# Dense attention on one core: GpSimd, not VectorE, adds up the probabilities

## The chip, the cores and the metric

One core of a Trainium2 chip. The metric is the device time of one execution of the whole program in microseconds (us), the median of several runs. Engines are named as in the profile: PE is TensorE, DVE is VectorE, ACT is ScalarE, POOL is GpSimd, SP issues most of the DMAs.

## What is computed

Two graph layers over 4096 nodes with 512 features. The change is inside the first, a dense attention whose scores are masked by the adjacency matrix:

```
h = relu(layernorm(x))
scores = (h @ Wq.T + bq) @ (key @ Wk.T + bk).T / scale          # 4096 x 4096
adj_scores = where(abs(scores * adj) < 1e-5, -1e9, scores * adj)
prob = softmax(adj_scores, axis=-1)
x = x + (prob @ v) @ Wm.T + bm
```

The second layer, an eight-headed graph attention and a small MLP, is the same code before and after.

## The kernel before

The attention stage works on 16 blocks of 256 queries (`QB`, `BLOCKS`). Scores are held transposed, keys on the partitions and queries along the free axis, so a block is 32 key tiles of 128x256, handled two at a time: 16 pairs (`JP`) of 128x512 float32 in the tile `strip`. For each block b:

- PE (`scores`, L485) makes a pair of score tiles with 24 matmuls in one of four PSUM banks (`SCORE_BANKS`, `RING` = 4). It goes on to pair k+4 when DVE has read pair k (`score_free`).
- DVE (`mask_scores`) multiplies each pair with the adjacency (L547, `product`), ACT turns it into a mark for tiny values (L661, L664), DVE applies the mark and keeps a running minimum (L557, L560, `negate`). GpSimd takes the extreme over the partitions (L692, `top_of`).
- The probabilities phase (`probabilities` on DVE, `exps` on ACT), for each pair k: DVE shifts the scores (L598, `shift`); ACT takes the exponential twice, into float16 as the high half in `prob` (L674) and into the float32 tile `weight` (L677); DVE subtracts the two for the low half (L602, `low`) and adds `weight` into the running sum `mass` (L610 a copy for the first pair, L613 for the others, `add_mass`).
- PE (`outputs`) first sums `mass` over the partitions against a column of ones (L508), then multiplies the halves with the values (L500 to L502), 12 matmuls of 512 columns for each pair.
- DVE (`finish`, L631 to L637) divides by the sums and adds x; GpSimd's queue loads and stores these rows (`move_rows`) and also casts the adjacency for the second layer (`narrow_edges`).

There is one `weight` tile and one `mass` tile. ACT's second exponential of pair k+1 waits until `mass` has taken pair k (`mass_done`) and until the low half of pair k is made (`low_done`). Every engine runs its own queue in program order; semaphores alone tie them. PE's order is scores(0), then for b from 1 to 15 scores(b), outputs(b-1), and at the end outputs(15). So while DVE and ACT make the probabilities of block b, PE is multiplying those of block b-1. For the first block there is nothing to multiply: PE makes four pairs of scores(1) and stops. For the last block PE waits for the whole sum, since L508 stands ahead of the products.

Of the kernel before, what the change touches and what calls it, by code (L numbers as in the profile page):

```python
# [17 lines left out]
ALU = mybir.AluOpType  # L18
# [21 lines left out]
def wait_alone(eng, sem, value, carrier):  # L40

    eng.wait_ge(sem, value)
    eng.sem_inc(carrier, 1)
# [365 lines left out]
def attention(nc, sems, d, psum, g, v, c_all, ht_dram, x1_dram, edge_dram):  # L409
# [3 lines left out]
    T, JP, BLOCKS = 4, 16, NODES // QB  # L413
    SCALE, MARK = 64.0 * UP, 2.0 ** 80
    with ExitStack() as ctx:
# [11 lines left out]
        weight = sb("weight", [P, 2, QB])  # L427
# [4 lines left out]
        mass = sb("mass", [P, 2, QB])  # L432
# [6 lines left out]
        prob_used, total_done, inv_done, res_done = (sem(n) for n in ("prob_used", "total_done", "inv_done", "res_done"))  # L439
# [91 lines left out]
        @block.vector  # L531
        def _(dve):

            dve.sem_inc(score_free, RING)
            for done in (pair_done, low_done, res_done, mass_done):
                dve.sem_inc(done, 1)
            nc.vector.memset(bound[:], MARK * SCALE * 1e-5).then_inc(bound_in, 1)
            nc.vector.memset(ones[:], 1.0).then_inc(ones_in, 1)

            def product(b, kk, j):  # L540

                k, bank, par = kk * RING + j, SCORE_BANKS[j % RING], j % 2
                n = b * JP + k
                dve.wait_ge(scored, n + 1)
                dve.wait_ge(adj_in[par], (b * (JP // 2) + kk * (RING // 2) + j // 2) * 16 + 16)
                for a in range(2):
                    ins = nc.vector.scalar_tensor_tensor(  # L547
                        out=strip[:, k * 2 + a, :], in0=psum[:, bank, a * QB:(a + 1) * QB],
                        scalar=c_all[:, bass.ds(k * 2 + a, 1)], in1=adj[:, par, a, :], op0=ALU.add, op1=ALU.mult)
                ins.then_inc(score_free, 1)  # L550

            def negate(b, k):

                n = b * JP + k
                t = strip[:, bass.ds(k * 2, 2), :]
                dve.wait_ge(mark_done, 1 + n + 1)
                nc.vector.scalar_tensor_tensor(out=t, in0=mark[:], scalar=-MASKED * SCALE, in1=t,  # L557
                                               op0=ALU.min, op1=ALU.subtract).then_inc(pair_done, 1)
                dve.wait_ge(pair_done, 1 + n + 1)
                nc.vector.tensor_tensor(least[:], least[:], t, ALU.min).then_inc(least_done, 1)  # L560

            def mask_scores(b, ended):

                nc.vector.memset(least[:], 3.0e38).then_inc(least_clear, 1)
                wait_alone(dve, least_clear, b + 1, sems.dve)
                product(b, 0, 0)

                def pairs(k0, k1):
                    with dve.Fori(k0, k1) as kk:
                        for j in range(RING):  # L570
                            product(b, kk, j + 1)
                            negate(b, kk * RING + j)

                ROUNDS = JP // RING
                if ended is None:
                    pairs(0, ROUNDS - 1)
                else:
                    pairs(0, 1)
                    finish(ended, 0)
                    pairs(1, ROUNDS - 1)  # L580
                    finish(ended, 1)
                for j in range(RING):
                    if j + 1 < RING:
                        product(b, ROUNDS - 1, j + 1)
                    negate(b, JP - RING + j)

                dve.wait_ge(least_done, b * JP + JP)
                nc.vector.scalar_tensor_tensor(out=least[:, 0, :], in0=least[:, 0, :], scalar=1.0, in1=least[:, 1, :],
                                               op0=ALU.mult, op1=ALU.min).then_inc(halves_done, 1)
                dve.wait_ge(halves_done, b * 2 + 1)  # L590
                nc.vector.tensor_scalar(least[:, 0, :], least[:, 0, :], -1.0, None, ALU.mult).then_inc(halves_done, 1)

            def probabilities(b):
                wait_alone(dve, top_row, b + 1, sems.dve)

                def shift(k):
                    t = strip[:, bass.ds(k * 2, 2), :]
                    nc.vector.tensor_tensor(t, t, least[:, 1:2, :].broadcast_to([P, 2, QB]), ALU.add).then_inc(shifted, 1)  # L598

                def low(k):  # L600
                    dve.wait_ge(weight_done, b * JP + k + 1)
                    nc.vector.tensor_tensor(prob[:, 1, bass.ds(k * 2, 2), :], weight[:], prob[:, 0, bass.ds(k * 2, 2), :],  # L602
                                            ALU.subtract).then_inc(low_done, 1)

                def add_mass(k, first=False):
                    if first:
                        if b is not FIRST:

                            wait_alone(dve, mass_summed, b, sems.dve)
                        nc.vector.tensor_copy(mass[:], weight[:]).then_inc(mass_done, 1)  # L610
                    else:
                        dve.wait_ge(mass_done, 1 + b * JP + k)
                        nc.vector.tensor_tensor(mass[:], mass[:], weight[:], ALU.add).then_inc(mass_done, 1)  # L613

                shift(0)
                shift(1)
                low(0)
                add_mass(0, True)
                with dve.Fori(1, JP - 1) as k:
                    shift(k + 1)  # L620
                    low(k)
                    add_mass(k)
                low(JP - 1)
                add_mass(JP - 1)

            def finish(b, s, banks=OUTPUT_BANKS):

                if s == 0:
                    dve.wait_ge(prob_used, b * JP + JP)
                    for i in range(2):  # L630
                        ins = nc.vector.tensor_copy(total[:, i:i + 1], psum[:, banks[2 + i], 0:1])  # L631
                    ins.then_inc(total_done, 1)
                    dve.wait_ge(total_done, b + 1)
                    nc.vector.reciprocal(inv[:], total[:]).then_inc(inv_done, 1)
                    dve.wait_ge(inv_done, b + 1)
                dve.wait_ge(res_in, (b * 2 + s) * 16 + 16)
                nc.vector.scalar_tensor_tensor(out=res[:], in0=psum[:, banks[s], :], scalar=inv[:, s:s + 1], in1=res[:],  # L637
                                               op0=ALU.mult, op1=ALU.add).then_inc(res_done, 1)

            FIRST = 0  # L640
            mask_scores(0, None)
            probabilities(FIRST)
            mask_scores(1, None)
            probabilities(1)
            with dve.Fori(2, BLOCKS) as b:
                mask_scores(b, b - 2)
                probabilities(b)
            for b, banks in ((BLOCKS - 2, OUTPUT_BANKS), (BLOCKS - 1, SCORE_BANKS)):
                for s in range(2):
                    finish(b, s, banks)  # L650
# [37 lines left out]
        @block.gpsimd  # L688
        def _(pool):
            def top_of(b):  # L690
                wait_alone(pool, halves_done, b * 2 + 2, sems.pool)
                nc.gpsimd.partition_all_reduce(least[:, 1, :], least[:, 0, :], P, RMAX).then_inc(top_row, 1)  # L692

            def move_rows(b):
                for s in range(2):
                    n = b * 2 + s
                    pool.dma_start(res[:], xv[n]).then_inc(res_in, 16)
                    wait_alone(pool, res_done, 1 + n + 1, sems.pool)
                    pool.dma_start(x1v[n], res[:]).then_inc(stored, 16)
                    wait_alone(pool, stored, n * 16 + 16, sems.pool)  # L700

            def narrow_edges(b):

                for n in range(2):
                    rows = bass.ds((b * 2 + n) * P, P)
                    pool.dma_start(edge_dram[rows, :], d["adjT"][rows, :]).then_inc(narrowed, 16)

            narrow_edges(0)
            top_of(0)
            narrow_edges(1)  # L710
            top_of(1)
            with pool.Fori(2, BLOCKS) as b:
                move_rows(b - 2)
                narrow_edges(b)
                top_of(b)
            for b in (BLOCKS - 2, BLOCKS - 1):
                move_rows(b)
            pool.wait_ge(narrowed, 2 * BLOCKS * 16)
# [1022 lines left out]
```

## Time and profile before

| what | us |
|---|---|
| median of 3 runs | 3507.03 |
| lowest and highest run | 3499.03, 3507.72 |
| the profiled execution, its own time | 3497.68 |
| its span | 3495.9 |
| PE busy in the span | 3236.5 |
| DVE busy | 2786.4 |
| ACT busy | 2226.1 |
| POOL busy | 259.2 |

The attention stage lies between about 296 and 1700 us of the span. "Span" is the stretch the trace covers, a little shorter than the time of the execution. A busy share says how long an engine ran instructions, not whether anything waited for it.

### The profile page before, as it was taken

To read this page: it belongs to the slowest core of one execution; us is meant where nothing else is said; L and a number is where in the kernel's file an instruction comes from. 1 tells how busy PE (TensorE), PEld (TensorE's weight loads), DVE (VectorE), ACT (ScalarE), POOL (GpSimd) and SP (SyncE) were. 2 spreads that over 40 slices of the span, in tenths; PEclk is the share of its full clock that TensorE was granted. 3 is DMA by queue.
4 is the path that set the end of the run, shared out by engine and by line. 5 is a ranking of instruction groups with operands and counts; after the bars stand their busy time and mean duration, and the time that the engine had idled before them with its cause. 6 is when DMAs were issued, how large, how long until landed. Compare 5 with 4: busy or idle time off the path is not lost. (4 is left out here: it accounts for less than half of the span.)

```text
span 3495.9 us, 99104 instructions
## 1 busy us (share of the span) xinstructions
PE 3236.5 (93%) x31452; PEld 2562.5 (73%) x31452; DVE 2786.4 (80%) x4254; ACT 2226.1 (64%) x3527; POOL 259.2 (7%) x344
## 2 busy tenths in 40 slices
PE   7988699999999999999679499999999999999777
PEld 4446466666666666665457399999999999999733
DVE  4665888888787788886246599999999999999876
ACT  2453544444444444443124499999999999999654
POOL 0221000000000000000012200000000000000022
PEclk8999899999999999999768799999999999999989
DMA  4444233333333333332110512222233222222133
GB/s 149 150 153 118 69 90 90 90 90 90 90 90 90 92 94 94 95 94 72 59 53 10 175 63 69 72 66 69 66 125 133 66 66 80 84 84 69 59 131 132
DMA packets 205596, 317.41 MB, mean 91 GB/s; under 512 B 12193, under 2 KB 152737, under 8 KB 203233
## 3 DMA queue, kind: packets, MB, share of 16 engines
q1 hardware_dynamic: 195808, 257.93, 22.6%
q0 software_dynamic: 9728, 58.73, 7.0%
q8 instruction: 32, 0.52, 0.1%
q14 instruction: 28, 0.22, 0.0%
HBM read 304.75 MB, written 78.97 MB: 110 GB/s over the span
## 5 line engine op out<-in xcount | busy, mean ns | idle before, releaser
L1242 ACT ACTIVATE gate<-s_row,gate_d 128x512 bf16<-128x512 f32 x2048 | 1258.1, 709 | 23.8 <-DVE upper L1269 22.6
L1371 PE MATMUL psum<-x_parts,upper 128*128 x8192 | 1222.7, 248 | 2.9 <-DVE lower L1273 2.9
L1371 PE MATMUL psum<-x_parts,lower 128*128 x6144 | 914.8, 221 | 0.0
L1371 PEld LDWEIGHTS psum<-x_parts,upper 128*128 128x128 bf16 x8192 | 798.0, 97 | 4.7 <-issue 3.3
L485 PE MATMUL psum<-h_t,g 128*128 128x256 f16 x6144 | 679.5, 274 | 49.7 <-DVE strip L547 34.9
L485 PEld LDWEIGHTS psum<-h_t,g 128*128 x6144 | 603.9, 98 | 125.9 <-issue 50.5
L1269 DVE TENSOR_TENSOR upper<-gate,edges 128x2048 bf16<-128x2048 bf16 x512 | 619.2, 1219 | 44.9 <-PE psum L1371 31.4
L1371 PEld LDWEIGHTS psum<-x_parts,lower 128*128 128x128 bf16 x6144 | 599.8, 98 | 1.8
L1273 DVE TENSOR_TENSOR lower<-edges,upper 128x1536 bf16<-128x1536 bf16 x512 | 485.2, 948 | 0.0
L501 PE MATMUL psum<-v,prob 128*128 (+1 forms) x1024 | 389.1, 380 | 0.0
L502 PE MATMUL psum<-v,prob 128*128 (+1 forms) x1024 | 389.0, 380 | 0.0
L500 PE MATMUL psum<-v,prob 128*128 (+1 forms) x1024 | 389.0, 380 | 0.0
L661 ACT ACTIVATE weight<-strip 128x512 f32 x256 | 161.3, 630 | 342.1 <-DVE strip L547 341.8
L1371 PE MATMUL psum<-x_minus,upper 128*128 x2048 | 332.3, 222 | 0.0
L674 ACT ACTIVATE prob<-strip x256 | 161.0, 629 | 219.9 <-PE psum L502 107.6
L547 DVE SCALAR_TENSOR_TENSOR strip<-psum,c_all,adj 128x256 f32 (+1 forms) x512 | 223.8, 479 | 93.5 <-PE psum L485 71.4
L602 DVE TENSOR_TENSOR prob<-weight,prob 128x512 f32 (+1 forms) x256 | 177.2, 692 | 136.9 <-ACT weight L677 136.9
L677 ACT ACTIVATE weight<-strip 128x512 f32 x256 | 160.3, 626 | 129.3 <-DVE mass L613 118.2
L1371 PE MATMUL psum<-x_parts,edges 128*128 x2048 | 202.2, 222 | 36.2 <-DMA edges<-edge_dram 30.7
L1371 PEld LDWEIGHTS psum<-x_minus,upper 128*128 128x128 bf16 x2048 | 200.0, 98 | 0.0
L598 DVE TENSOR_TENSOR strip<-strip,least 128x512 f32 (+1 forms) x256 | 174.1, 685 | 28.5 <-POOL least L692 28.5
L664 ACT ACTIVATE mark<-weight,bound 128x512 bf16<-128x512 f32 x256 | 184.9, 722 | 8.3
(180 smaller groups left out, 3367.5 us busy)
## 6 DMA issues: line engine op xcount, KB each, us to landing
adj<-adjT SPq DMA_DIRECT2D x256, 256.0 KB, 2.7
edges<-edge_dram SPq DMA_DIRECT2D x64, 1024.0 KB, 5.3
edge_dram<-adjT POOLq DMA_DIRECT2D x32, 1024.0 KB, 11.0
s_row<-srow_dram SPq DMA_DIRECT2D x64, 256.0 KB, 3.2
key_t<-keyT SPq DMA_DIRECT2D x8, 1024.0 KB, 6.0
x_tile<-x SPq DMA_DIRECT2D x32, 256.0 KB, 3.1
value_t<-valueT SPq DMA_DIRECT2D x8, 1024.0 KB, 5.5
ht_dram<-h_stage SPq DMA_DIRECT2D x16, 512.0 KB, 2.9
```

The lines of the kernel that those rows point to most:

```text
L485: last = nc.tensor.matmul(psum[:, bank, a * QB:(a + 1) * QB], key[kh], h_t[:, hh, t, :], start=first, stop=(t == T - 1 and kh == 1))
L500: nc.tensor.matmul(out, high, v[:, 0, jt, :], start=start, stop=False)
L501: nc.tensor.matmul(out, high, v[:, 1, jt, :], start=False, stop=False)
L502: last = nc.tensor.matmul(out, low, v[:, 0, jt, :], start=False, stop=stop)
L547: ins = nc.vector.scalar_tensor_tensor(out=strip[:, k * 2 + a, :], in0=psum[:, bank, a * QB:(a + 1) * QB], scalar=c_all[:, bass.ds(k * 2 + ...
L598: nc.vector.tensor_tensor(t, t, least[:, 1:2, :].broadcast_to([P, 2, QB]), ALU.add).then_inc(shifted, 1)
L602: nc.vector.tensor_tensor(prob[:, 1, bass.ds(k * 2, 2), :], weight[:], prob[:, 0, bass.ds(k * 2, 2), :], ALU.subtract).then_inc(low_done, 1)
L664: nc.scalar.activation(mark[:], weight[:], ACT.Relu, scale=-MARK, bias=bound[:, 0:1]).then_inc(mark_done, 1)
L1242: ins = nc.scalar.activation(gate[:, c % RING, a], s_row[:, h % 2], ACT.Sigmoid, scale=GATE, bias=node["gate_d"][:, t:t + 1, gr * GROUP + h])
L1269: nc.vector.tensor_tensor(upper[:, slot], gate[:, slot], edges[:, t:t + CHUNK, :], ALU.mult).then_inc(above_done, 1)
L1273: nc.vector.tensor_tensor(lower[:, c % RING], edges[:, c * CHUNK:c * CHUNK + BELOW, :], upper[:, c % RING, 0:BELOW], ALU.subtract).then_in ...
L1371: return nc.tensor.matmul(psum[:, h * SUBS + s, cols], stationary, x[:, head, tile:tile + 1].rearrange("p o h q c -> p (o h q c)"), start= ...
```

## The change

`add_mass` leaves DVE. GpSimd gets a function `add_weights` behind `top_of` in each block: it waits for `weight` of each pair and copies it (first pair) or adds it into `mass`. ACT still waits for both `mass_done` and `low_done` ahead of the next second exponential, and the number of `weight` and `mass` tiles stays one each. GpSimd's loads and stores of rows stand behind the sixteen additions of the block before.

```diff
@@ DVE, probabilities(b)
-                shift(0)
-                shift(1)
-                low(0)
-                add_mass(0, True)
-                with dve.Fori(1, JP - 1) as k:
+                shift(0)
+                with dve.Fori(0, JP - 1) as k:
                     shift(k + 1)
                     low(k)
-                    add_mass(k)
                 low(JP - 1)
-                add_mass(JP - 1)
@@ GpSimd
+            def add_weights(b, first_block):
+
+                wait_alone(pool, weight_done, b * JP + 1, sems.pool)
+                if not first_block:
+                    wait_alone(pool, mass_summed, b, sems.pool)
+                nc.gpsimd.tensor_copy(mass[:], weight[:]).then_inc(mass_done, 1)
+                with pool.Fori(1, JP) as k:
+                    pool.wait_ge(weight_done, b * JP + k + 1)
+                    wait_alone(pool, mass_done, 1 + b * JP + k, sems.pool)
+                    nc.gpsimd.tensor_tensor(mass[:], mass[:], weight[:], ALU.add).then_inc(mass_done, 1)
...
             with pool.Fori(2, BLOCKS) as b:
                 move_rows(b - 2)
                 narrow_edges(b)
                 top_of(b)
+                add_weights(b, False)
```

On DVE, in the loop over the blocks from 2 on, this is the loop over the pairs and what follows it (a line with no sign stands in both kernels; line numbers of the loop's own instructions differ, L619 before and L606 now):

```order
 L602 REGISTER_ALU
 L602 TENSOR_TENSOR prob<-weight,prob 128x512
-L612 REGISTER_ALU
-L613 TENSOR_TENSOR mass<-mass,weight 128x512 [waits mass_done]
-L619 REGISTER_ALU
-L619 COMPARE_AND_BRANCH
+L606 REGISTER_ALU
+L606 COMPARE_AND_BRANCH
 L602 TENSOR_TENSOR prob<-weight,prob 128x512 [waits weight_s]
-L613 TENSOR_TENSOR mass<-mass,weight 128x512 [waits mass_done]
```

Two of DVE's three instructions for a pair stay, the shift and the low half. On GpSimd, in the same loop over the blocks, this now stands between the reduction over the partitions (L676 there) and the row transfers of the next block (`weight_s` is the semaphore `weight_done`):

```order
+L676 ISA [waits halves]
+L676 ISA least<-least 128x256
+L42 ISA
+L683 COPY mass<-weight 128x512 [waits weight_s,mass_summed]
+L684 UNCONDITIONAL_BRANCH
+L684 ISA
+L42 REGISTER_ALU [waits weight_s]
+L687 ISA [waits mass_done]
+L687 TENSOR_TENSOR mass<-mass,weight 128x512
+L684 REGISTER_ALU
+L684 COMPARE_AND_BRANCH
```

The copy and the addition moved here from DVE, each behind a wait for ACT's `weight`; the addition has one more queue entry for its own predecessor.

## Rows read from the trace of the kernel before

**Rows 1.** The profile page: the span, and busy time by engine.

```profile
span 3495.9 us, 99104 instructions
...
PE 3236.5 (93%) x31452; PEld 2562.5 (73%) x31452; DVE 2786.4 (80%) x4254; ACT 2226.1 (64%) x3527; POOL 259.2 (7%) x344
```

**Rows 2.** Waits, 340 to 1600 us: total us, times, longest.

```profile
PE psum L485 <- DVE strip L547: 34.9, 1, 34.9
```

**Rows 3.** Timeline of PE, second block's scores: start, length, what, count, idle before.

```profile
383.51 33.79 PE L485 MATMUL psum<-h_t,g 128*128 128x256 f16 x288 [34.89 <-DVE strip L547]
417.14 0.95 PE L508 MATMUL psum<-ones,mass 128*128 128x1 f32 x8
```

**Rows 4.** Timeline of PE, a block in the middle (block 9).

```profile
1048.58 42.08 PE L485 MATMUL psum<-h_t,g 128*128 128x256 f16 x384
1090.50 0.95 PE L508 MATMUL psum<-ones,mass 128*128 128x1 f32 x8
```

**Rows 5.** Timeline of DVE, start of the same block's probabilities phase.

```profile
1096.84 1.29 DVE L598 TENSOR_TENSOR strip<-strip,least 128x512 f32<-128x512 f32 x2 [1.43 <-POOL least L692]
1099.16 0.69 DVE L602 TENSOR_TENSOR prob<-weight,prob 128x512 f16<-128x512 f32 x1 [1.03 <-ACT weight L677]
...
1101.24 0.69 DVE L602 TENSOR_TENSOR prob<-weight,prob 128x512 f32 x1 [0.45 <-ACT weight L677]
1101.85 0.69 DVE L613 TENSOR_TENSOR mass<-mass,weight 128x512 f32<-128x512 f32 x1
```

**Rows 6.** Timeline of ACT, second exponentials of the same stretch.

```profile
1100.34 0.63 ACT L677 ACTIVATE weight<-strip 128x512 f32 x1 [0.69 <-DVE mass L610]
...
1102.68 0.63 ACT L677 ACTIVATE weight<-strip 128x512 f32 x1 [0.81 <-DVE mass L613]
```

**Rows 7.** Groups of POOL by shape, whole span: busy us, mean ns, idle before.

```profile
L395 POOL TENSOR_TENSOR v<-v_sum,v 128x512 f32 x28 | 31.8, 1158 | 42.5 <-ACT v L314 42.5
L873 POOL COPY stage<-fac_parts 128x48 bf16<-128x48 bf16 x8 | 3.2, 395 | 0.0
```

**Rows 8.** Timeline of DVE in the second layer's features, 1938 us.

```profile
1938.23 0.68 DVE L1040 TENSOR_TENSOR words<-words,stage 128x512 f32<-128x512 f32 x1
1938.83 1.62 DVE L1042 TENSOR_TENSOR stage<-words,stage 128x512 f16<-128x512 f32 x1
```

**Rows 9.** Timeline of POOL at the same moment.

```profile
1938.24 1.67 POOL L867 TENSOR_TENSOR stage<-words,stage 128x512 bf16<-128x512 f32 x1
```

**Rows 10.** Timeline of DVE, first block's low halves to the second block's mask phase.

```profile
346.12 0.69 DVE L602 TENSOR_TENSOR prob<-weight,prob 128x512 f16<-128x512 f32 x1 [0.82 <-ACT weight L677]
...
380.41 0.69 DVE L602 TENSOR_TENSOR prob<-weight,prob 128x512 f16<-128x512 f32 x1 [0.81 <-ACT weight L677]
...
382.48 1.66 DVE L547 SCALAR_TENSOR_TENSOR strip<-psum,c_all,adj 128x256 f32<-128x256 f32 x4 [0.23 <-DVE least L564]
385.13 0.69 DVE L557 SCALAR_TENSOR_TENSOR strip<-mark,strip 128x512 bf16 x1 [0.99 <-ACT mark L664]
...
387.29 0.68 DVE L557 SCALAR_TENSOR_TENSOR strip<-mark,strip 128x512 bf16 x1
...
389.40 0.68 DVE L557 SCALAR_TENSOR_TENSOR strip<-mark,strip 128x512 bf16 x1
```

**Rows 11.** Groups of DVE up to 1700 us: the steps of `finish`.

```profile
L637 DVE SCALAR_TENSOR_TENSOR res<-psum,inv,res 128x512 f32<-128x512 f32 x32 | 23.9, 748 | 15.1 <-DMA res<-x 13.0
...
L631 DVE COPY total<-psum 128x1 f32<-128x1 f32 x32 | 3.5, 150 | 37.6 <-PE psum L502 37.6
```

**Rows 12.** Timeline of DVE, last block: last mask, first shift.

```profile
1598.21 0.69 DVE L557 SCALAR_TENSOR_TENSOR strip<-mark,strip 128x512 f32<-128x512 bf16 x1 [0.30 <-ACT mark L664]
...
1601.85 1.29 DVE L598 TENSOR_TENSOR strip<-strip,least 128x512 f32<-128x512 f32 x2 [1.43 <-POOL least L692]
```

**Rows 13.** Timeline of PE at the last block's sums.

```profile
1640.78 1.84 PE L508 MATMUL psum<-ones,mass 128*128 128x1 f32 x8 [2.85 <-DVE mass L613]
```

**Rows 14.** DMA issues of the page: count, KB, us to landing.

```profile
res<-x POOLq DMA_DIRECT2D x32, 256.0 KB, 3.1
```

More of the change, by code:

```diff
@@ L534, in _ @@
             dve.sem_inc(score_free, RING)
-            for done in (pair_done, low_done, res_done, mass_done):
+            for done in (pair_done, low_done, res_done):
                 dve.sem_inc(done, 1)
@@ L603, in low @@
                                             ALU.subtract).then_inc(low_done, 1)
[L605 to L613, printed above, removed]
                 shift(0)
-                shift(1)
-                low(0)
-                add_mass(0, True)
-                with dve.Fori(1, JP - 1) as k:
+                with dve.Fori(0, JP - 1) as k:
                     shift(k + 1)
                     low(k)
-                    add_mass(k)
                 low(JP - 1)
-                add_mass(JP - 1)
             def finish(b, s, banks=OUTPUT_BANKS):
@@ L638, in finish @@
                                                op0=ALU.mult, op1=ALU.add).then_inc(res_done, 1)
-            FIRST = 0
             mask_scores(0, None)
-            probabilities(FIRST)
+            probabilities(0)
             mask_scores(1, None)
@@ L706, in narrow_edges @@
                     pool.dma_start(edge_dram[rows, :], d["adjT"][rows, :]).then_inc(narrowed, 16)
+            pool.sem_inc(mass_done, 1)
             narrow_edges(0)
             top_of(0)
+            add_weights(0, True)
             narrow_edges(1)
             top_of(1)
+            add_weights(1, False)
             with pool.Fori(2, BLOCKS) as b:
```

## The prediction

> **What bounds the kernel now.** I read the page first, then who waits for whom, then the timelines of PE, DVE and ACT over one block, and last every place where GpSimd already does arithmetic. The page gives PE 3236.5 of 3495.9 us, DVE 80% and POOL 7% [rows 1]. That invites the thought that work should move from DVE to GpSimd, but busy shares don't say who waits. The waits do: from 340 to 1600 us PE waits for DVE once, for 34.9 us [rows 2]. It is at the start, where PE has four pairs of the second block's scores and DVE is still in the first block's probabilities [rows 3]. After that PE runs without a gap: its sums start at 417.14 in block 1 and at 1090.50 in block 9 [rows 3, 4], eight blocks in 673.36 us, 84.17 us each. At the end PE waits 2.85 us for the last addition [rows 13]. So DVE's time in the probabilities phase counts in full in two places, the first block and the last. In the 14 blocks between it counts only beyond its slack.
>
> **One pair before.** ACT's second exponential starts at 1100.34 [rows 6]; call that A. The low half starts at A + 0.90, the addition at A + 1.51 and ends at A + 2.20 [rows 5], and the next second exponential starts at 1102.68, 0.14 us behind that end [rows 6]. The circle is exponential, low half, addition, exponential: 2.34 us in this pair, 2.33 in most. The shift lies in the shadow of the exponential. I call this period T.
>
> **What is removed and added.** DVE loses 240 additions of 0.69 us [rows 5] and 16 copies. GpSimd gets them. The trace has 28 GpSimd instructions with two 128x512 float32-sized inputs from SBUF, 1158 ns each [rows 7]; I take 1.16 us for an addition alone. Were the two engines independent, the addition would begin about when the low half does and T would be 0.90 + 1.16 + 0.14 = 2.20, a little shorter than now. So the first question is whether they are independent.
>
> The trace answers it at one moment of the second layer. DVE starts a subtraction with both inputs in SBUF at 1938.23 and ends it at 1938.91; GpSimd starts one at 1938.24 and needs 1.67 us instead of 1.16, until 1939.91. DVE's next one, again with two SBUF inputs, starts at 1938.83 and lasts 1.62 us instead of 0.69, until 1940.45, 0.54 behind GpSimd's end [rows 8, 9]. They did not share; they took turns: DVE, GpSimd, DVE. The Trainium skill says this as a rule (SBUF — State Buffer, section "Who interferes with whom"): a VectorE instruction with two SBUF inputs contends with a GpSimd instruction that reads SBUF, and the second to issue blocks until the first is finished. By the rule T is a sum of the turns, without it 2.20; the trace agrees with it.
>
> Both instructions that DVE keeps are of that kind: the low half reads `weight` and `prob`, the shift reads `strip` and `least`. The low half and the addition wait for the same semaphore, so they meet every time. Two orders are possible, and both are worked out from these rows.
> - DVE first: the low half starts at A + 0.90, and GpSimd's addition ends 1.68 behind its start (1939.91 less 1938.23), at A + 2.58. With 0.14 to 0.16 for the signal T is 2.72 to 2.74.
> - GpSimd first: it starts at about A + 0.86, ends at A + 2.02, and the low half ends 0.54 later, at A + 2.56; ACT waits for that too. T is 2.70.
>
> The queued shift runs behind and ends by A + 3.16, ahead of the next low half at A + T + 0.90, so it costs nothing. I take T = 2.72, 0.39 more than now, though DVE does a third less.
>
> The Trainium skill has another price (GPSIMD Engine Reference, section "Performance versus the Vector engine"): an add of 2048 float32 columns is 1.96 times slower there than on VectorE. An estimate by that is 1.35 us for 512 columns, and T would be 2.9; the 28 instructions of this trace measure 1.16, and the sum keeps to them.
>
> The first pair of a block is a copy on GpSimd. No copy of this size is in the trace: 0.40 us for 48 columns is below it [rows 7], and the two-input 1.16 above. Behind the low half's end at A + 1.59 that gives 0.4 to 1.0 us and the signal, an interval of 2.1 to 2.7; I take 2.45, a little over the middle, because 512 columns are nearer to the second row's size. An error of 0.3 here is worth 16 times that, 5 us.
>
> **First block.** From its first low half at 346.12 to the second block's first product at 382.48 are 36.36 us [rows 10]. New: 2.45 + 14 x 2.72 + 1.46, where 1.46 is the way from the last low half at 380.41 to that product, 2.07 [rows 10], less the last addition's turn of 0.61 (1.51 less 0.90), which is gone from DVE. Sum 42.0. PE restarts 5.6 us later.
>
> **Blocks 2 to 15.** How long is DVE's own circle, if PE is never late? From the first product to the first mask step 2.65; 15 steps of 2.11 (387.29 to 389.40) make 31.65 [rows 10]; `finish` 2 x 0.15 + 2 x 0.75 and a reciprocal, 1.9 in turns [rows 11]; last mask step to first shift 3.64 [rows 12]; first shift to first low half 2.32 [rows 5]; then 2.45 + 14T; then 1.6 to the next product (1.46 and 0.14 for a wait on the emptied tile). Together 46.2 + 14T. It has to stay under PE's 84.17. Before, with T = 2.33 and the copy's 2.08, it was 79.1, and PE set the pace with 5 us of slack. The point where DVE's circle takes over is T = 2.71. At 2.72 it is 84.3, 0.1 us over, 1.5 us in 14 blocks. Each further 0.01 of T costs 2 us over the 14 blocks: this is the steepest term.
>
> **Last block.** First shift at 1601.85 [rows 12], PE's sums at 1640.78 [rows 13]: 38.93. New: 2.32 + 2.45 + 38.1 + 1.68 + 0.15 = 44.7, so 5.8 us more.
>
> **What else moves.** GpSimd's row load now stands behind its last addition, which ends about when the next mask phase begins; `finish` needs it after four pairs, some 10 us later, and such loads land in 3.1 us [rows 14]. At the very end one load starts late, beside PE's last 42 us. The reduction over the partitions and the adjacency cast are issued ahead of the additions as before. All this I cost at nothing; it is covered by those 10 us, and if the cover were gone it would be 3 us a block.
>
> **The sum.** 5.6 + 1.5 + 5.8 = 12.9 us with T = 2.72; 10.8 with 2.70 (no term from the middle blocks); 17.5 with 2.74 (5.9 + 5.5 + 6.1). I take 14. The profiled execution's own time of 3497.68 would become 3511.7 (span 3509.9); it lies 9.4 us below the median of the runs, 3507.03, and I forecast for the median: 3521.
>
> **The rivals.**
> 1. *No contention.* If the meeting in the second layer had another cause, T is 2.20. The first block gains 14 x 0.13 + 0.61, about 2.4 us, less or more by the copy; the middle blocks nothing, as PE paces them; the last about 0. Time 3504.6, no change. For it: only a few meetings in the trace. Against it: both sides were long at once, each by about the other's turn. This is the case that isn't slower, and it decides where T is below 2.65 (first and last block together then cost under 10 us). Chance 0.10.
> 2. *Turns that cost more than two.* If GpSimd's addition takes 1.3 us when its output is also its input, or each hand-over costs 0.1, T is 2.85 to 2.9. DVE's circle is then 2.0 to 2.6 us over PE's, 28 to 37 us in 14 blocks, and the ends cost 7 to 9 us each: 3550 to 3561. Nothing in the rows speaks for it, but the threshold is so near that any underestimate lands here. Chance 0.20.
> 3. *The shift gets in ahead of the addition.* If a waiting shift takes the second turn, T is 2.70 + 0.60, 3.3. The circle is 92.4, 8.2 over, 115 us in the middle and 28 at the ends: 3650. In rows 8 and 9 the waiting GpSimd instruction went ahead of DVE's next one, which speaks against it. Chance 0.07.
>
> **How the numbers follow.** The forecast, T between 2.67 and 2.80, has 0.63; its own range is 3513 to 3535. From below, rival 1 stays out except for its edge; above, rival 2 is mostly taken in and rival 3 left out: 3507 to 3562. A change of 0.3%, 10.5 us, is about what a measurement of this kernel can tell from no change. The forecast lies only a little above that, so a fifth of its chance falls within it, with all of rival 1 but a trace: faster 0.04, same 0.21, slower 0.75.
>
> **What would show it.** In the profile after: PE's first wait for DVE at 40 to 41 us instead of 34.9; its last before the sums at 8 to 9 instead of 2.85; GpSimd's additions at about 1.7 us, or, if it is first, the low halves at about 1.6 and the additions at 1.16; low halves 2.7 us apart in the first block; sums of PE 84.2 to 84.6 us apart in the middle, with a wait of PE at pair four of a block if it is more. I am wrong if the additions last 1.16 and the low halves 0.69 (rival 1), if low halves are 2.85 apart or more (rivals 2 and 3), or if the row loads show up ahead of `finish`.

## The result and the profile after

| | us |
|---|---|
| median after | 3808.89 (3807.22 to 3814.24, 4 runs) |
| median before, same measurement | 3503.03 (3496.3 to 3507.72, 4 runs) |
| ratio | 1.0877 (1.0858 to 1.0896) |
| span of the profiled execution | 3806.6 (before 3495.9) |

The change costs 306 us (3808.89 less 3503.03); the forecast was 14, and 3562 the end of its range. The direction was right, the size more than twenty times too small. The page first, its totals by engine, to be laid beside [rows 1]:

```profile
span 3806.6 us, 100727 instructions
...
PE 3269.5 (86%) x31452; PEld 2575.6 (68%) x31452; DVE 2841.1 (75%) x3998; ACT 2231.9 (59%) x3527; POOL 676.3 (18%) x600
```

DVE has 256 instructions fewer and is busy 55 us longer: an instruction held at SBUF counts as busy. The waits from 340 to 1900 us (total, times, longest), where before there was one wait of PE for DVE [rows 2]:

```profile
PE psum L485 <- DVE strip L547: 291.5, 16, 49.2
...
DVE strip L598 <- POOL least L676: 164.5, 15, 12.6
POOL mass L687 <- issue: 129.9, 15, 9.3
...
DVE strip L547 <- DMA adj<-adjT: 9.9, 2, 9.8
```

PE now waits in every block, 49.2 us in the second (forecast 40 to 41), and 26.56 us ahead of the last sums (forecast 8 to 9). DVE waits 164.5 us for the reduction over the partitions, and GpSimd stands 8.7 us on average ahead of the first addition of a block, 15 times, for nothing the profile names ("issue"). GpSimd's timeline over the last rows of one block and the first of the next shows the reduction (L676) and the copy behind it:

```profile
1126.47 1.51 POOL L687 TENSOR_TENSOR mass<-mass,weight 128x512 f32<-128x512 f32 x1 [1.11 <-ACT weight L661]
...
1161.52 1.17 POOL L701 DMA_DIRECT2D edge_dram<-adjT  x2 [2.89 <-DMA x_dram<-res]
1176.70 1.08 POOL L676 PARTITION_ALL_REDUCE least<-least  x1 [14.01 <-issue]
1180.49 0.61 POOL L683 COPY mass<-weight 128x512 f32<-128x512 f32 x1 [2.71 <-ACT weight L661]
```

and DVE's beside it, where [rows 12] had 1.43 us of waiting:

```profile
1166.54 0.29 DVE L591 TENSOR_SCALAR least<-least 128x256 f32<-128x256 f32 x1
1177.93 1.29 DVE L598 TENSOR_TENSOR strip<-strip,least 128x512 f32<-128x512 f32 x2 [11.10 <-POOL least L676]
```

DVE is done at 1166.83, yet the reduction starts at 1176.70. The instructions of its line in that window (duration min/median/max, first and last start) say what lies between:

```profile
L676 POOLq MODIFY_POOL_CONFIG  x2: 11/11/11, 1167.0 to 1167.0; - x2
L676 POOL PARTITION_ALL_REDUCE least<-least x1: 1082/1082/1082, 1176.7 to 1176.7; - x1
```

and those of the first addition's line, a block earlier, with GpSimd's timeline of the same place:

```profile
L687 POOLq MODIFY_POOL_CONFIG  x2: 11/11/11, 1080.1 to 1080.1; - x2
L687 POOL TENSOR_TENSOR mass<-mass,weight x1: 1253/1253/1253, 1087.1 to 1087.1; 128x512 f32<-128x512 f32 x1
```

```profile
1077.87 0.61 POOL L683 COPY mass<-weight 128x512 f32<-128x512 f32 x1 [2.71 <-ACT weight L661]
...
1087.10 1.25 POOL L687 TENSOR_TENSOR mass<-mass,weight 128x512 f32<-128x512 f32 x1 [8.62 <-issue]
1089.72 1.48 POOL L687 TENSOR_TENSOR mass<-mass,weight 128x512 f32<-128x512 f32 x1 [1.37 <-ACT weight L661]
1092.32 1.73 POOL L687 TENSOR_TENSOR mass<-mass,weight 128x512 f32<-128x512 f32 x1 [1.12 <-ACT weight L661]
```

A pair of `MODIFY_POOL_CONFIG` stands ahead of each: 9.7 us pass behind it before the reduction runs, 7.0 us before the addition. The copy between the two has none. The pair alone doesn't make the gap. In the whole trace the additions' line has one ahead of every addition, and only the first of a block stands still behind it:

```profile
L687 POOLq MODIFY_POOL_CONFIG  x480: 11/11/11, 349.9 to 1953.1; - x160
L687 POOL TENSOR_TENSOR mass<-mass,weight x240: 1252/1733/1792, 357.3 to 1953.2; 128x512 f32<-128x512 f32 x120
```

That gives theory A: the reduction's code and that of `tensor_tensor` aren't resident on GpSimd together; this kernel now changes from one to the other and back in every block, on the path both times. Rival B: the gaps come from GpSimd being held at SBUF or by its DMA work.

The pair itself, DVE, GpSimd and ACT of one moment, answers to [rows 5, 6]:

```profile
1100.78 0.69 DVE L602 TENSOR_TENSOR prob<-weight,prob 128x512 f32 x1 [0.48 <-ACT weight L661]
1101.38 1.76 DVE L598 TENSOR_TENSOR strip<-strip,least 128x512 f32 x1
```

```profile
1100.86 1.74 POOL L687 TENSOR_TENSOR mass<-mass,weight 128x512 f32<-128x512 f32 x1 [1.11 <-ACT weight L661]
```

```profile
1099.89 0.63 ACT L661 ACTIVATE weight<-strip 128x512 f32 x1 [1.36 <-POOL mass L687]
...
1102.74 0.63 ACT L661 ACTIVATE weight<-strip 128x512 f32 x1 [1.36 <-POOL mass L687]
```

Low half, then addition, then shift: the turns are in one of the two orders worked out from [rows 8, 9], DVE first. A pair takes 2.85 us.

### The profile page after: what moved, and what is told of

It reads as the page before. It is cut to its first block and busy times, and to the rows that moved or that the text cites. A ratio compares the mean times of both kernels' runs of the same rounds, so it can differ in the third digit from the quotient of the medians.

```text
span 3806.6 us, 100727 instructions
## 1 busy us (share of the span) xinstructions
PE 3269.5 (86%) x31452; PEld 2575.6 (68%) x31452; DVE 2841.1 (75%) x3998; ACT 2231.9 (59%) x3527; POOL 676.3 (18%) x600
## 2 busy tenths in 40 slices
DMA packets 205596, 317.41 MB, mean 83 GB/s; under 512 B 12192, under 2 KB 152736, under 8 KB 203232
## 5 line engine op out<-in xcount | busy, mean ns | idle before, releaser
L485 PE MATMUL psum<-h_t,g 128*128 128x256 f16 x6144 | 712.4, 281 | 307.0 <-DVE strip L547 292.4
L485 PEld LDWEIGHTS psum<-h_t,g 128*128 x6144 | 617.8, 101 | 402.3 <-issue 312.2
L598 DVE TENSOR_TENSOR strip<-strip,least 128x512 f32 (+1 forms) x256 | 380.1, 1490 | 175.9 <-POOL least L676 175.9
L687 POOL TENSOR_TENSOR mass<-mass,weight 128x512 f32<-128x512 f32 x240 | 402.3, 1676 | 389.8 <-ACT weight L661 251.4
L1226 POOL DMA_DIRECT2D enc_dram<-enc x64 | 34.7, 543 | 1290.7 <-DVE enc L1320 1208.4
```

What stands on the lines that cost most here:

```text
L485: last = nc.tensor.matmul(psum[:, bank, a * QB:(a + 1) * QB], key[kh], h_t[:, hh, t, :], start=first, stop=(t == T - 1 and kh == 1))
L687: nc.gpsimd.tensor_tensor(mass[:], mass[:], weight[:], ALU.add).then_inc(mass_done, 1)
```

## The experiments

All ratios are to the kernel before on the same chip, whose median was 3506.49 us beside e1 to e4, 3499.65 beside e5 to e7 and 3503.45 beside e8c.

**e1_loads_only.** The kernel before, with this on GpSimd behind each reduction:

```diff
+                wait_alone(pool, spare_done, b + 1, sems.pool)
+                nc.gpsimd.tensor_tensor(spare[:, 0:1], spare[:, 1:2], spare[:, 2:3], ALU.add).then_inc(spare_done, 1)
```

> The kernel before, with the additions left on VectorE, and one GpSimd tensor_tensor on a single column behind the reduction of each block (it adds constants that nobody reads). Theory A, code loading: GpSimd's reduction over the partitions and its tensor_tensor cannot be resident together, and every change from one to the other takes 8.6 to 9.9 us, the gaps seen in the profile after. Then this column alone makes each reduction of blocks 1 to 15 start some 9.4 us late; VectorE's circle goes from 79.1 to 88.5 us against TensorE's 84.17, 4.3 us in each of 14 blocks, and 9 us at the last: 60 + 9, 3572 us against 3503, with as many waits of VectorE for GpSimd at about 11 us. Rival B, the whole loss comes from VectorE and GpSimd taking turns at SBUF, and the gaps are GpSimd being held back by VectorE or by its DMA work: one column takes no turn worth naming, 3503 us, reductions start 0.2 us behind the last of `least`.

Measured 3590.59 us, ratio 1.0242 (1.0220 to 1.0263). One unread column in each block costs 2.4%. Its lines in the profile, first its own, then GpSimd's reduction:

```profile
L699 POOLq MODIFY_POOL_CONFIG  x32: 98/98/98, 344.1 to 1694.4; - x32
L699 POOL TENSOR_TENSOR spare<-spare x16: 182/183/682, 350.8 to 1701.2; 128x1 f32<-128x1 f32 x16
```

```profile
1150.36 1.08 POOL L694 PARTITION_ALL_REDUCE least<-least  x1 [13.97 <-issue]
1158.12 0.18 POOL L699 TENSOR_TENSOR spare<-spare 128x1 f32<-128x1 f32 x1 [6.68 <-issue]
```

B is out as the cause of the gaps: one column takes no turn worth naming, and both gaps are there. The loss is 84 us (3590.59 less 3506.49) where 69 were expected; between the two profiled executions it is 93 (spans 3589.3 and 3495.9). The waits (87.0 us for DVE ahead of L487 instead of 34.9, and 12.5 instead of 2.85 at the end) make 62 of these 93. Most of the rest is in the matmuls: the 288 behind a stall take 33.0 to 34.5 us here, those of an unbroken block 31.6 (three quarters of the 42.08 in [rows 4]), some 2 us more in each of 13 blocks. Around the stall that ends at 1102.47, in ten-us windows from 1085 to 1115, the granted clock is 1.00 (2.4 GHz), 0.85 with the stall in it, and 0.98.

**e2_turns_only.** The changed kernel without the reduction over the partitions:

```diff
-                nc.gpsimd.partition_all_reduce(least[:, 1, :], least[:, 0, :], P, RMAX).then_inc(top_row, 1)
+                nc.gpsimd.tensor_copy(least[:, 1, :], least[:, 0, :]).then_inc(top_row, 1)
```

> The changed kernel with the reduction over the partitions left out (a GpSimd copy of 256 columns stands in its place, so each partition is shifted by its own minimum). Theory A: no code is changed any more, both gaps vanish, and what is left is the turns: a pair takes 2.85 us as in the profile after, VectorE's circle is 43.8 + 2.2 + 14 x 2.85 less 0.5 for the shorter step, 85.4 us, 1.3 over TensorE's 84.17, 18 us in 14 blocks; the ends cost 7 and 8 us, and 7 us come back because the first reduction's own load is gone: about 3528 us. Rival B (the gaps belong to the turns or to the DMA work): the gaps stay, about 3800 us.

Measured 3532.58 us, ratio 1.0070 (1.0048 to 1.0091). 276 of the 306 us vanish with the one instruction that needs the other code, and all 240 additions now wait for ACT's `weight` alone. The kernel is 26 us slower than the one before, where 14 were forecast for the whole change. It also saves the first load (5.6 us) and, in each of 16 blocks, 0.7 us between a copy of 0.40 us and the reduction of 1.08.

**e3_early_code.** The changed kernel, with a reduction of one column early in the mask phase:

```diff
+                wait_alone(pool, spare_done, b + 1, sems.pool)
+                nc.gpsimd.partition_all_reduce(spare[:, 0:1], spare[:, 1:2], P, RMAX).then_inc(spare_done, 1)
```

> The changed kernel with one more reduction, of one column that nobody reads, issued by GpSimd early in each block's mask phase, behind the first row load and ahead of its waits. Theory A: the code of the reduction is then loaded while GpSimd has nothing to do, the real reduction starts 0.2 us behind its input instead of 9.9, and the other gap, ahead of the first addition, stays. Each of 14 blocks becomes 9.6 us shorter (103.6 to 94.0), first and last about 9 each: 3809 - 152, about 3657 us. Rival B: an instruction more and nothing gained, 3809 or more.

Measured 3682.14 us, ratio 1.0504 (1.0487 to 1.0522): 127 us back of 152 expected. Its GpSimd timeline tells why:

```profile
1071.57 0.67 POOL L679 PARTITION_ALL_REDUCE spare<-spare  x1 [6.21 <-issue]
...
1104.29 1.09 POOL L683 PARTITION_ALL_REDUCE least<-least  x1 [4.23 <-DVE least L593]
1108.09 0.61 POOL L690 COPY mass<-weight 128x512 f32<-128x512 f32 x1 [2.71 <-ACT weight L663]
1119.35 1.25 POOL L694 TENSOR_TENSOR mass<-mass,weight 128x512 f32<-128x512 f32 x1 [10.65 <-issue]
```

The load now falls ahead of the unread reduction (L679), where nobody waits for it, and the real one (L683) waits for DVE alone, as before the change. The gap ahead of the first addition grew from 8.62 to 10.65 us in this block. Over all 16 blocks such gaps make 153.9 us here and 138.3 in the changed kernel. These 16 us are most of the missing 25; why the gaps grew, no run shows.

**e4_one_input.** As e2_turns_only, the low halves left out:

```diff
-                    nc.vector.tensor_tensor(prob[:, 1, bass.ds(k * 2, 2), :], weight[:], prob[:, 0, bass.ds(k * 2, 2), :],
-                                            ALU.subtract).then_inc(low_done, 1)
+                    nc.vector.bn_stats(stats_w[:], weight[:].rearrange("p a i -> p (a i)")).then_inc(low_done, 1)
```

> As e2_turns_only, and the low half on VectorE is replaced by statistics over `weight` (the low halves stay zero): an instruction of nearly the same length, 0.68 us, that reads one tensor from SBUF instead of two. It tells why a pair takes 2.85 us. If the addition waits because the low half reads two tensors from SBUF, it now starts and ends at once: about 1.25 us, the length of the first addition of a block in the profile after, the pair takes 0.97 + 1.25 + 0.14 = 2.36 us, and only the shift behind it is held. If any VectorE instruction on SBUF holds GpSimd, the addition stays at 1.7 and the pair at 2.85 us.

The statistics (`bn_stats`) read `weight` alone and write six columns. Measured 3498.31 us in one run. DVE and GpSimd at one pair:

```profile
360.73 0.69 DVE L605 BATCH_NORM_STATS2 stats_w<-weight 128x6 f32<-128x512 f32 x1 [0.26 <-ACT weight L663]
361.34 1.37 DVE L601 TENSOR_TENSOR strip<-strip,least 128x512 f32 x1
```

```profile
360.90 1.26 POOL L689 TENSOR_TENSOR mass<-mass,weight 128x512 f32<-128x512 f32 x1 [0.98 <-ACT weight L663]
363.14 1.27 POOL L689 TENSOR_TENSOR mass<-mass,weight 128x512 f32<-128x512 f32 x1 [0.98 <-ACT weight L663]
```

Two instructions of DVE, each 0.69 us when alone. The one with one SBUF input runs beside the addition untouched, and leaves it untouched (1.26 us instead of 1.74); the one with two is held until the addition ends at 362.16 and ends 0.55 later. A pair takes 2.24 us, where 2.36 were expected.

The statistics differ from the low half in more than their inputs: they are another operation and write less. The trace before has the meeting without that difference. In the second layer DVE's L1033 is a `tensor_tensor` of 512 columns like the low half, but takes one of its inputs from PSUM:

```profile
1888.77 1.29 DVE L1033 TENSOR_TENSOR words<-psum,fac 128x512 f32<-128x512 f32 x2
```

```profile
1888.77 1.14 POOL L867 TENSOR_TENSOR x_parts<-words,x_parts 128x512 bf16<-128x512 f32 x1 [1.58 <-ACT x_parts L968]
```

Neither is stretched: two of L1033 take 1.29 us at 1940.58 too, where GpSimd is idle. In every meeting with L867 one of L1033 takes 0.68 or 0.69 us.

**e7_turns_two_weights.** As e2_turns_only, with a second `weight` tile; `exps` alternates between them and waits one pair less:

```diff
-                    act.wait_ge(mass_done, 1 + n)
-                    wait_alone(act, low_done, 1 + n, sems.act)
+                    if not (isinstance(n, int) and n == 0):
+                        act.wait_ge(mass_done, n)
+                        wait_alone(act, low_done, n, sems.act)
```

> As e2_turns_only (additions on GpSimd, the reduction over the partitions left out, so no change of code), with a second `weight` tile. The two engines still take turns, but the exponential and the hand-over now lie beside them. A pair is then the sum of the turns alone, 0.69 + 1.13 + 0.54, about 2.4 us instead of 2.85; VectorE's circle is 79 us, under TensorE's 84.17, and the 20 us of e2_turns_only in the middle vanish: about 3500 us. If the turns alone make the 2.85 us, the time stays near 3532 us.

Measured 3497.42 us, ratio 0.9999 (0.9988 to 1.0010). A pair takes 2.27 us, near the sum of the turns (expected: 0.69 + 1.13 + 0.54). Here GpSimd's addition goes ahead of the low half, and the low half is the one that is held:

```profile
356.03 1.75 DVE L603 TENSOR_TENSOR prob<-weight,prob 128x512 f32 x1
357.70 0.68 DVE L599 TENSOR_TENSOR strip<-strip,least 128x512 f32 x1
358.30 1.75 DVE L603 TENSOR_TENSOR prob<-weight,prob 128x512 f32 x1
```

**e8b_copies and e8c_copies.** The changed kernel with the real reduction, and on GpSimd for each pair

```diff
-                    nc.gpsimd.tensor_tensor(mass[:], mass[:], weight[:], ALU.add).then_inc(mass_done, 1)
+                    nc.gpsimd.tensor_copy(mass[:], weight[:]).then_inc(mass_done, 1)
```

> The changed kernel with each addition on GpSimd replaced by a copy of `weight` into `mass`; the sum is left out, and TensorE sums a tile of ones in the place of `mass`. The real reduction stays, and as many GpSimd instructions per pair. Theory A, the gaps belong to the change between the reduction's code and the addition's: a copy has stood right behind the reduction in the profile after without a gap, so both gaps vanish in all blocks; a copy of 0.61 us takes its turn, a pair takes about 2.3 us, and the time is that of the kernel before, some 3500 us. Rival: the gaps come with any GpSimd arithmetic between two reductions: about 3750 us.

> The same kernel as e8b_copies, whose profiled execution took 10777 us and whose other execution took 3508.04 us: a disturbed profile tells nothing of the pattern. Expected as there: both gaps gone, about 3500 us, a pair of about 2.3 us; rival about 3750 us.

The sum is left out: TensorE sums a tile of ones in its place. A first version without that tile, e8_copies, has no time. e8b_copies took 10779.09 us in one execution and 3508.04 in the other, so it was repeated as e8c_copies, which gave 3507.43 us, ratio 1.0016 (1.0004 to 1.0029). With reduction and 16 GpSimd instructions per block on the same semaphores, both gaps are gone, and the code is changed once in the stage:

```profile
L678 POOLq MODIFY_POOL_CONFIG  x2: 12/12/12, 338.3 to 338.4; - x2
```

```profile
L689 POOL COPY mass<-weight x240: 611/616/1011, 349.7 to 1645.6; 128x512 f32<-128x512 f32 x120
```

```profile
1101.72 1.06 POOL L678 PARTITION_ALL_REDUCE least<-least  x1 [4.15 <-DVE least L593]
1105.49 0.61 POOL L685 COPY mass<-weight 128x512 f32<-128x512 f32 x1 [2.71 <-ACT weight L663]
1107.64 0.62 POOL L689 COPY mass<-weight 128x512 f32<-128x512 f32 x1 [1.54 <-ACT weight L663]
```

Shown by e1_loads_only, e2_turns_only, e3_early_code and this run together: the gaps need both the reduction and `tensor_tensor` in the loop, they come at each change between the two, and they move to the early reduction where one is put in. That the time goes into moving code is the reading of it, from the name of the instruction ahead of the gap; the page counts 317.41 MB of DMA in both kernels, so none of its counts shows the code being moved.

**e5_ends and e6_two_weights.** The kernel before with what the prediction's reading of it points to. e5_ends runs one unread reduction at the start and lets the last block's sums wait behind fifteen pairs:

```diff
+            wait_alone(pool, spare_done, 1, sems.pool)
+            nc.gpsimd.partition_all_reduce(spare[:, 0:1], spare[:, 1:2], P, RMAX).then_inc(spare_done, 1)
             top_of(0)
...
                 pe.wait_ge(low_done, 1 + b * JP + JP)
+                if banks is not OUTPUT_BANKS:
+                    sums()
                 key_tile(2 * JP - 2, False, False)
```

> The kernel before, additions on VectorE, with two edits at the ends of the attention stage: GpSimd runs the reduction on one unread column at the start, so that its code is loaded ahead of the first real one (which started 7.0 us behind its input, the others 1.4); and for the last block TensorE multiplies fifteen pairs before it takes the sums, instead of waiting for them first. Theory A (code loading, and the two ends of the stage are the places where time counts in full): 5.6 us from the first, 2.85 us of waiting and about 3 us of slower matmuls behind that wait from the second, 11 to 12 us in all: ratio 0.9967. Rival B (the first reduction is late for another reason): 6 us, ratio 0.998.

Measured 3488.44 us, ratio 0.9968 (0.9957 to 0.9980); expected 0.9967. In the traces the last product of the stage ends at 1676.4 us instead of 1686.6. e6_two_weights keeps both edits and adds the second `weight` tile, with the additions on DVE.

> As e5_ends, with a second `weight` tile, so that ScalarE's second exponential no longer waits for the addition of the pair before it, only for that of two pairs before. VectorE is then the bound of the phase with three turns of 0.61 us, a pair takes 1.83 to 1.9 us instead of 2.33. In the middle nothing changes, TensorE sets the pace; the first block gains 15 x 0.45 = 7 us. With the 11 to 12 us of e5_ends 18 to 19 us: ratio 0.9947. If the circle through the one tile is not what makes a pair 2.33 us long, the ratio is that of e5_ends.

Measured 3479.93 us, ratio 0.9950 (0.9937 to 0.9963); expected 0.9947. Of this the second tile makes 8.5 us (3488.44 less 3479.93). PE's one stall in the second block shrinks from 34.89 us [rows 3] to 29.55 and 21.26:

```profile
379.14 34.40 PE L487 MATMUL psum<-h_t,g 128*128 128x256 f16 x288 [29.55 <-DVE strip L555]
```

```profile
371.05 33.55 PE L488 MATMUL psum<-h_t,g 128*128 128x256 f16 x288 [21.26 <-DVE strip L556]
```

e6_two_weights beats both kernels, the one before by 0.5% and the changed one by 8.5%.

## Why the prediction was wrong

**The step that failed** stands under "What else moves": "The reduction over the partitions and the adjacency cast are issued ahead of the additions as before. All this I cost at nothing". They are issued as before, but the first no longer starts as before. Of 306 us the runs give the reduction's code 127 (after less e3_early_code) and the addition's code 150 (e3_early_code less e2_turns_only; that difference also holds the reduction itself, about 0.7 us a block, and its first load). The turns make about 34 (e2_turns_only less e4_one_input, which has one run). The three add up to 311, 5 too many, as e4_one_input also has no first load and a pair of 2.24 us instead of 2.33. The split between the two codes is not sharp either, for with one gap hidden the other grew by 16 us in all.

The clue was in the trace before, and I read past it. Its GpSimd has the pair of `MODIFY_POOL_CONFIG` once in this stage, at 337.2, and the reduction starts at 342.8 though its input was ready at 336.98. DVE's wait there is 7.03 us against 1.43 in [rows 5, 12]. I took it for part of the start.

```profile
L692 POOL PARTITION_ALL_REDUCE least<-least x16: 1063/1063/1083, 342.8 to 1600.6; - x16
L692 POOLq MODIFY_POOL_CONFIG  x2: 12/12/12, 337.2 to 337.2; - x2
```

```profile
336.69 0.29 DVE L591 TENSOR_SCALAR least<-least 128x256 f32<-128x256 f32 x1
344.01 1.29 DVE L598 TENSOR_TENSOR strip<-strip,least 128x512 f32<-128x512 f32 x2 [7.03 <-POOL least L692]
```

A rule of the Trainium skill (GPSIMD Engine Reference, section "Instruction dispatch") puts about 6 us on the first call into freshly loaded code, with no visible instruction; the trace before agrees with 5.6, and after the change 7.0 and 9.7 were measured, dearer than the rule. No rival of mine had this mechanism, so the range couldn't hold it. That the forecast had the direction right owes nothing to it: it came from the turns.

**What bounds the kernel: held.** Time in the probabilities phase counts in full at the two ends and in the middle only beyond a slack of 5 us. e5_ends was forecast from that reading and the length of the first load, e6_two_weights from the circle through the one tile besides, and both met it.

**The turns: right in kind, too small in size.** I took T = 2.72. The addition ends 1.82 us behind the low half's start (1102.60 less 1100.78), not 1.68, so T is 2.85. The addition alone takes 1.26 us (e4_one_input), where I took the 1.16 of [rows 7]. Both have two inputs, but in rows 7 `v` is float16, as input and as output, and this one is float32 throughout and writes the tile that it reads; which of these makes the 0.1 us, no run tells. By my own table 2.85 is the edge of rival 2, 3550. e2_turns_only came to 3532.58; with 5.6 us for the first load and 0.7 us for each of 16 reductions added back, an estimate, that is 3549. So the turns alone would have landed at the edge of rival 2, above the forecast's own range. (By the prediction's own terms T = 2.80 ends that range at 3538, not at 3535.)

**First pair's copy: right.** It takes 0.61 us and no new code, inside the 0.4 to 1.0 assumed.

**The adjacency cast: missed for one block.** `narrow_edges(1)` stood ahead of block 1 and now stands behind sixteen additions. It is issued at 397.98 and meets the loads of that block; DVE waits 9.77 us for `adj` (9.5 in e2_turns_only, where it is issued at 385.62), and PE 6.93 in a second stall. The prediction counted it as unmoved.

```profile
411.51 0.88 DVE L547 SCALAR_TENSOR_TENSOR strip<-psum,c_all,adj 128x256 f32 x2 [9.77 <-DMA adj<-adjT]
```

**What a stall costs beside itself: left out.** In the changed kernel the 288 matmuls behind a stall take 33.0 to 34.5 us instead of 31.6. In the block that restarts at 1128.80 they take 33.29, and the granted clock from 1128 to 1138 is 0.79. That is about 2 us in each block.

**No contention (rival 1): false.** In e4_one_input the turn vanishes between two instructions of equal length when DVE's has one SBUF input. The trace before could have settled it: beside the meetings of [rows 8, 9], where both DVE instructions have two SBUF inputs, it has the unstretched ones of L1033 with one. The chance of 0.10 was more than that trace left.

## What to carry to other kernels

Before moving work to GpSimd, list what else it runs in the same loop: two kinds of instruction that aren't resident together cost a load at every change, here 6 to 11 us, and one column is enough. Here they were the reduction over the partitions and `tensor_tensor`; other pairs have to be measured. Look in the trace for an engine that has its input and doesn't start, above all the first time. An addition on GpSimd beside VectorE instructions with two SBUF inputs is not parallel work but a place in a queue. And a circle through a single tile was cheaper to open here with a second tile, 8.5 us gained, than by moving one of its steps.

## What the hardware showed that was not expected

- A load of GpSimd code did not have one length: 5.6 us before the change, 7.0 ahead of the addition, 9.7 ahead of the reduction. GpSimd's idle time ahead of the first addition of a block was 8.05 to 9.26 us in the changed kernel and 8.19 to 10.65 in e3_early_code. Why they differ stays open.
- GpSimd's copy ran behind the reduction (0.61 us) without a load, and 240 more did in e8c_copies. The two codes that exclude each other are those of the reduction and of `tensor_tensor`.
- The load started only when the instruction's input was there: the reduction's pair of `MODIFY_POOL_CONFIG` stands at 1167.0, its input was ready at 1166.83. So an instruction of the same kind put in early hides it, as in e3_early_code.
